# Transposing the rounded rows by DMA instead of on TensorE, between two ternary layers

**Trace summary.** One profiled execution on the slowest core, in us unless ns is written; L12 is line 12 of the kernel. 1 busy time (PEld: TensorE's weight loads), 2 busy tenths in 40 slices (PEclk: granted clock), 3 DMA queues, 4 the chain that ended last, 5 costly groups with the idle time before them and its releaser, 6 DMA issues.

```text
span 1655.6 us, 19005 instructions; the slowest of 8 cores (1637.6 to 1655.6 us)
## 1 busy us (share of the span) xinstructions
PE 1363.6 (82%) x6466; PEld 608.7 (37%) x6466; DVE 1008.9 (61%) x902; ACT 845.9 (51%) x736; POOL 59.3 (4%) x108
## 2 busy tenths in 40 slices
PE   1689997999999999987999585133999999999727
PEld 0344443443333333333434243121444444444303
DVE  3884546349999999832364678787434545421346
ACT  4543454249999999711154678888323223223231
POOL 0000001000000000000000000000001001011000
PEclk9899999999999999998999787555999999999868
DMA  9773867436666666298337844243647668659898
GB/s 295 242 240 132 242 206 238 138 112 196 201 199 192 195 197 203 88 230 158 64 70 197 203 147 146 101 164 135 222 152 250 233 229 280 228 168 292 280 288 256
DMA packets 97022, 323.33 MB, mean 195 GB/s; under 512 B 9488, under 2 KB 17680, under 8 KB 74080
## 3 DMA queue, kind: packets, MB, share of 16 engines
q1 hardware_dynamic: 56064, 224.41, 42.3%
q0 software_dynamic: 17024, 55.65, 14.2%
q10 hardware_dynamic: 23840, 42.07, 6.8%
HBM read 283.56 MB, written 56.62 MB: 205 GB/s over the span
## 4 chain that ended last, share of the span: by engine, by line
PE 49%; DMA 18%; issue 12%; DVE 12%; ACT 7%; SPq 1%; ACTq 1%; POOL 0%; DVEq 0%; POOLq 0%
PE pm L1077 20%; PE pm L919 11%; DMA zb<-S2sc 6%; PE pm L1003 5%; PE pm L1050 4%; DVE d L744 3%; PE pm L988 3%; DMA row<-S1sc 3%; DMA WgB<-Wg 3%; DMA xt<-x_sh 2%; PE pm L966 2%; DMA w1f<-w1blk 2%; DMA ssc<-sev 1%; ACT k2T L567 1%; PE pm L1065 1%
## 5 line engine op out<-in xcount | busy, mean ns | idle before, releaser
L1077 PE MATMUL pm<-sg,k2T 128*128 128x512 bf16 x2048 | 449.8, 383 | 41.9 <-ACT sg L604 40.5
L919 PE MATMUL pm<-sl,k1T 128*128 128x512 bf16 x2048 | 467.4, 385 | 12.8 <-ACT k1T L487 12.8
L1077 PEld LDWEIGHTS pm<-sg,k2T 128*128 128x128 bf16 x2048 | 201.8, 99 | 289.7 <-issue 53.2
L919 PEld LDWEIGHTS pm<-sl,k1T 128*128 128x128 bf16 x2048 | 196.1, 99 | 281.1 <-issue 66.7
L604 ACT ACTIVATE sg<-w2f 128x2048 bf16<-128x2048 f32 x62 | 118.3, 1909 | 238.2 <-PE pm L1077 231.0
L854 DVE TENSOR_REDUCE aw<-w2f 128x1 f32<-128x2048 f32 x64 | 145.7, 2285 | 139.1 <-DMA w2f<-w2blk 139.1
L1065 PE MATMUL pm<-eyeb_t,k2c 128*128 128x128 bf16 x512 | 54.7, 285 | 125.4 <-DVE k2c L846 97.1
L430 ACT ACTIVATE sl<-w1f 128x2048 bf16<-128x2048 f32 x64 | 121.1, 1901 | 19.8 <-DMA w1f<-w1blk 12.8
L1050 PE MATMUL pm<-WoB,yfB 128*128 128x512 bf16 x512 | 119.1, 397 | 10.5 <-ACT sev L547 9.5
L1003 PE MATMUL pm<-xnT_ow,WgB 128*128 128x512 bf16 x512 | 116.4, 387 | 13.6 <-DMA WgB<-Wg 13.6
L630 DVE TENSOR_REDUCE aw<-w1f 128x1 f32<-128x2048 f32 x48 | 109.2, 2276 | 0.1
(11 more groups left out here) (109 smaller groups left out, 1302.5 us busy)
## 6 DMA issues: line engine op xcount, KB each, us to landing
w1f<-w1blk SPq DMA_DIRECT2D x80, 1024.0 KB, 7.2
w2f<-w2blk SPq DMA_DIRECT2D x64, 1024.0 KB, 5.2
S1sc<-ev ACTq DMA_DIRECT2D x128, 256.0 KB, 5.0
row<-S1sc SPq DMA_DIRECT2D x32, 1024.0 KB, 7.4
w2f<-w2blk POOLq DMA_DIRECT2D x16, 1024.0 KB, 9.7
xt<-x_sh POOLq DMA_DIRECT2D x8, 1024.0 KB, 7.4
WgB<-Wg POOLq DMA_DIRECT2D x16, 512.0 KB, 9.1
WoB<-Wo POOLq DMA_DIRECT2D x4, 2048.0 KB, 24.7
```

The costliest lines, as they stand in the source:

```text
L919: m = e.matmul(bank(n % 4), k1T[:, k * TOWN + t * 128:k * TOWN + (t + 1) * 128], sl_of(ib)[:, k * 512:(k + 1) * 512], start=(k == 0), stop ...
L1077: m = e.matmul(bank(t), k2T[t][:, ic * 128:(ic + 1) * 128], sg2[q % 4][:, c * 512:(c + 1) * 512], start=(ic == 0), stop=(ic == 63))
```

**Timings so far.**

- time, median of 3 runs: 1652.72 us (1651.62 to 1671.26)
- profiled execution: 1657.18 us, span of its slowest core 1655.6 us
- busy share of TensorE / VectorE / ScalarE: 82% / 61% / 51%
- TensorE transposes (L1065): 54.7 us, x512
- granted TensorE clock, 927 to 1026 us: 0.79 to 0.84
- granted TensorE clock, 1026 to 1154 us: 0.50 to 0.55
- DMA share, 1026 to 1124 us: 0.36 to 0.39

**Task.**

```python
xn = layernorm(x)
s = attn(xn)                    # recurrent state, gate; ends with y_full @ Wo
def bit_linear(x, w, b, dim):   # every row: normalize, round to -128..127
    x_norm = x / sqrt(mean(x*x) + 1e-6) * dim**-0.5
    scale = 127 / max(abs(x_norm), 1e-5)
    x_q = clip(round(x_norm * scale), -128, 127) / scale
    return x_q @ (sign(w) * mean(abs(w))).T + b
h = gelu(bit_linear(xn, w1, b1, 2048))     # 8192 columns
g = silu(bit_linear(h, w2, b2, 8192))      # 2048 columns
out = x + s * g
```

**Patch.** Both halves of every tile are now scaled alike: VectorE takes quarters 0 and 2, ScalarE quarters 1 and 3 (before, ScalarE took part from tile 4 on). VectorE rounds whole quarters of 2048 columns to bf16, into a k2T buffer that is not yet in use (for the last tile, into four buffers of its own). SyncE then issues one transposing DMA for each quarter, 512 KB, into k2T; a tile's transposes are issued in turn with the next tile's row loads, and a tile's first one waits until the tile before is transposed whole. TensorE's transposes and ScalarE's copies are gone. The Wo groups stand on TensorE without anything in between, and ScalarE evicts eight in each of the first four tiles: after the scaling in tile 0, four of them among the Gelus in tiles 1 to 3. GpSimd's loads of Wo blocks 2 and 3 move behind the statistics of tiles 0 and 1.

```diff
@@ -192,7 +192,7 @@
 
         b1B = sb("b1B_t", 6 * KB, INNER, F32)
         row = sb("row", 102 * KB, INNER, F32)
-        k2c = [sb(f"k2c{i}", (134 + 2 * i) * KB, 1024, BF16) for i in range(2)]
+        k2s = [sb(f"k2s{i}", at * KB, 2048, BF16) for i, at in enumerate((134, 138, 102, 106))]
         sev = [sb("sev0", 138 * KB, 512, F32), sb("sev1", 140 * KB, 512, F32), sb("sev2", 4 * KB, 512, F32)]
         WoB = [sb("WoB0", 142 * KB, 16 * 512, BF16), sb("WoB1", 190 * KB, 16 * 512, BF16)]
         k2T = ([sb(f"k2T{i}", (38 + 16 * i) * KB, INNER, BF16) for i in range(4)]
@@ -244,7 +244,7 @@
         row_in = [S(f"row_in{i}") for i in range(4)]
         z_done, ge_done, sq2_done, mx_done = S("z_done"), S("ge_done"), S("sq2_done"), S("mx_done")
         hst, pw2_done = S("row_stat"), S("pw2_done")
-        q1_done, q2_done, tp_done, tev_done = S("q1_done"), S("q2_done"), S("tp_done"), S("tev_done")
+        q1_done, q2_done, k2T_in = S("q1_done"), S("q2_done"), S("k2T_in")
         wo_in = [S(f"wo_in{i}") for i in range(2)]
         wo_done, sev_done = S("wo_done"), S("sev_done")
         s_out = [S(f"s_out{i}") for i in range(3)]
@@ -288,6 +288,12 @@
         def x_ready(v):
             return (xf_in[v % 4], 16 * (v // 4 + 1)) if v < 24 else (x8_in[v - 24], 16)
 
+        def k2_place(t, c):
+
+            if t == 7:
+                return k2s[c][:]
+            return k2T[(1, 2, 3, 6, 5, 6, 7)[t]][:, c * 2048:(c + 1) * 2048]
+
         def gate_banks(c):
             return pm[:, 3072:4096] if c % 2 else pm[:, 0:1024]
 
@@ -315,7 +321,7 @@
 
         def wo_of(t):
 
-            return range((0, 10, 18, 25, 32)[min(t, 4)], (10, 18, 25, 32, 32)[min(t, 4)])
+            return range(8 * min(t, 4), 8 * min(t + 1, 4))
 
         def wo_bank(u):
             return bank((0, 1, 2, 3, 6, 7)[u % 6])
@@ -352,14 +358,31 @@
             e.wait_ge(sgn1, 64)
             e.wait_ge(abs1, 48)
             e.wait_ge(resum1, 16)
+            def turn_rows(t, c):
+
+                if c == 0 and t >= 1:
+                    e.wait_ge(k2T_in, 16 * 4 * t)
+                if t == 4 and c == 0:
+                    e.wait_ge(wo_done, 32)
+                e.wait_ge(q2_done, 4 * t + c + 1)
+                e.dma_start_transpose(out=k2T[t].rearrange("p (k r) -> p k r", r=128)[:, 16 * c:16 * c + 16, :],
+                                      in_=k2_place(t, c)).then_inc(k2T_in, 16)
+
             for t in range(8):
                 for c in range(4):
                     if t >= 1:
-                        e.wait_ge(q2_done, 8 * (t - 1) + 2 * c + 2)
+                        e.wait_ge(q2_done, 4 * (t - 1) + c + 1)
                     e.dma_start(out=row[:, c * 2048:(c + 1) * 2048].rearrange("p (b i) -> p b i", b=4),
                                 in_=S1_hbm[t, 4 * c:4 * c + 4].rearrange("b p i -> p b i")).then_inc(row_in[c], 16)
+                    if t >= 1:
+                        turn_rows(t - 1, c)
 
             e.wait_ge(z_done, 32)
+            for i in range(3):
+                e.dma_start(out=w2f[i][:], in_=w2_hbm[ORDER2[i][0]]).then_inc(w2_in[i], 16)
+            for c in range(4):
+                turn_rows(7, c)
+
             def b2_load(db):
                 e.dma_start(out=b2B[db % 2][:], in_=b2B_hbm[:, db * 512:(db + 1) * 512]).then_inc(b2_in[db % 2], 16)
 
@@ -394,13 +417,12 @@
                 e.dma_start(out=out_hbm[(v % 8) * 128:(v % 8 + 1) * 128, (v // 8) * 512:(v // 8 + 1) * 512],
                             in_=zb[v % 6][:]).then_inc(o_out[v % 6], 16)
 
-            for i in range(PLACE2[48]):
-                if i >= 3:
-                    e.wait_ge(sgn2, SIGNS2[i - 3])
-                    e.wait_ge(abs2, SUMS2[i - 3])
+            for i in range(3, PLACE2[48]):
+                e.wait_ge(sgn2, SIGNS2[i - 3])
+                e.wait_ge(abs2, SUMS2[i - 3])
                 e.dma_start(out=w2f[i % 3][:], in_=w2_hbm[ORDER2[i][0]]).then_inc(w2_in[i % 3], 16)
                 if i == 8:
-                    e.wait_ge(q2_done, 64)
+                    e.wait_ge(q2_done, 32)
                     for j in range(3):
                         e.wait_ge(s_out[j], 16 * (11, 11, 10)[j])
                     b2_load(0)
@@ -555,6 +577,9 @@
                     rc = row[:, c * 2048:(c + 1) * 2048]
                     e.wait_ge(z_done, n + 1)
                     e.activation(out=rc, in_=rc, func=AF.Gelu).then_inc(ge_done, 1)
+                    if 1 <= t < 4 and c % 2:
+                        for u in us[c - 1:c + 1]:
+                            wo_evict(u)
                 for c in range(4):
                     n = 4 * t + c
                     e.wait_ge(ge_done, n + 1)
@@ -562,31 +587,24 @@
                         e.wait_ge(sq2_done, n)
                     if c == 0 and t >= 1:
                         e.wait_ge(hst, 6 * t)
-                    if c == 0 and t == 4:
-                        e.wait_ge(wo_done, 32)
-                    e.activation(out=k2T[t][:, 0:2048], in_=row[:, c * 2048:(c + 1) * 2048], func=AF.Square,
+                    e.activation(out=k2s[0][:], in_=row[:, c * 2048:(c + 1) * 2048], func=AF.Square,
                                  accum_out=hs[:, c:c + 1]).then_inc(sq2_done, 1)
                 if t == 7:
                     for q in range(2):
                         e.wait_ge(w2_in[q], 16)
                         e.activation(out=sg2[q][:], in_=w2f[q][:], func=AF.Sign).then_inc(sgn2, 1)
-                for u in us:
+
+                e.wait_ge(hst, 6 * t + 6)
+                e.wait_ge(mx_done, 4 * t + 4)
+                if t == 0:
+                    e.wait_ge(magic_set, 1)
+                for c in (1, 3):
+                    rc = row[:, c * 2048:(c + 1) * 2048]
+                    e.wait_ge(sq2_done, 4 * t + 4)
+                    e.activation(out=rc, in_=rc, func=AF.Identity, scale=hs[:, 13:14],
+                                 bias=magic[:, 0:1]).then_inc(q1a_done, 1)
+                for u in us if t == 0 else us[4:]:
                     wo_evict(u)
-                if t >= 4:
-
-                    e.wait_ge(hst, 6 * t + 6)
-                    e.wait_ge(mx_done, 4 * t + 4)
-                    if t == 4:
-                        e.wait_ge(magic_set, 1)
-                    for c in (1, 3):
-                        rc = row[:, c * 2048:(c + 1) * 2048]
-                        e.wait_ge(sq2_done, 4 * t + 4)
-                        e.activation(out=rc, in_=rc, func=AF.Identity, scale=hs[:, 13:14],
-                                     bias=magic[:, 0:1]).then_inc(q1a_done, 1)
-                for p in range(8):
-                    n = 8 * t + p
-                    e.wait_ge(tp_done, n + 1)
-                    e.activation(out=k2T[t][:, p * 1024:(p + 1) * 1024], in_=bank_bf(4 + n % 2), func=AF.Copy).then_inc(tev_done, 1)
 
 
             def silu(v):
@@ -598,7 +616,7 @@
                     i = PLACE2[q]
                     e.wait_ge(*w2_ready(i))
                     if q < 4:
-                        e.wait_ge(q2_done, 64)
+                        e.wait_ge(k2T_in, 16 * 32)
                     else:
                         e.wait_ge(f2_done, 8 * (q - 3))
                     e.activation(out=sg2[q % 4][:], in_=w2f[i % 3][:], func=AF.Sign).then_inc(sgn2, 1)
@@ -833,18 +851,27 @@
                 e.wait_ge(hst, 6 * t + 6)
                 for c in range(4):
                     rc = row[:, c * 2048:(c + 1) * 2048]
-                    if t >= 4 and c % 2:
-                        e.wait_ge(q1a_done, 2 * (t - 4) + c // 2 + 1)
+                    if c % 2:
+                        e.wait_ge(q1a_done, 2 * t + c // 2 + 1)
                     else:
                         e.tensor_scalar(out=rc, in0=rc, scalar1=hs[:, 13:14], scalar2=MAGIC, op0=ALU.mult,
                                         op1=ALU.add).then_inc(q1_done, 1)
-                        e.wait_ge(q1_done, 4 * t + c + 1 if t < 4 else 16 + 2 * (t - 4) + c // 2 + 1)
-                    for p in range(2):
-                        n = 8 * t + 2 * c + p
-                        if n >= 2:
-                            e.wait_ge(tp_done, n - 1)
-                        e.tensor_scalar(out=k2c[p][:], in0=row[:, (2 * c + p) * 1024:(2 * c + p + 1) * 1024],
-                                        scalar1=MAGIC, scalar2=None, op0=ALU.subtract).then_inc(q2_done, 1)
+                        e.wait_ge(q1_done, 2 * t + c // 2 + 1)
+                    if c == 0 and t == 3:
+                        e.wait_ge(wo_done, 24)
+                    if c == 0 and t == 4:
+                        e.wait_ge(wo_done, 32)
+                    if c == 0 and t == 5:
+                        e.wait_ge(k2T_in, 16 * 16)
+                    if c == 0 and t == 6:
+                        e.wait_ge(wo_done, 32)
+                    if c == 0 and t == 7:
+                        for j in range(3):
+                            e.wait_ge(s_out[j], 16 * (11, 11, 10)[j])
+                    if c == 2 and t == 7:
```

(26 more changed lines are left out.)

**Outcome.** Run time went up by 4.6%.

The changed kernel takes 1734.62 us (median) where the kernel before takes 1655.24 us on the same chip: ratio 1.0457, interval 1.0386 to 1.0527. The profiled execution took 1733.92 us, its slowest core 1732.3 us. The stage from the first scaling of a row tile to the first matmul of the second layer grew from 308.7 to 385.4 us, +76.7 us; the two profiled spans, 1655.6 and 1732.3 us, differ by the same 76.7 us, so on balance nothing of it lies elsewhere.

What follows compares the result with a forecast made beforehand. Between the two large matmul layers (308.7 us) no engine is full; each tile's serial chain bounds. Terms: -28 + 12 + 4 = -12 us, or -30 if transposes hide; taken as -20, giving 1632 us, range 1590 to 1700.

Steps and rivals of the forecast that it cites:

- the price of the transposes in the queue: SyncE's queue, transposes behind row loads: last quarter 6 to 9 us later, half absorbed; six tiles lose 2 us each, 12 us.
- existing slack: Row loads of a tile: with the shorter rounding, it absorbs about half of the last quarter's 6 to 9 us delay.
- The gain in the first two tiles: Tiles 0 and 1, with transposes and evictions out of the chain: from 50 to about 36 us each, worth 28 us.
- 36 us: Time forecast for each of the first two tiles, which took 50 us each before the change.
- The rounding: End of each tile's chain, where VectorE waited for transposes between: rounding should shrink by about 2 us per tile.
- The tail: Before the second layer: the last tile's transposes end perhaps 4 us later than TensorE's did.
- The way named for the other side: SyncE's queue: a transpose holding it 6 us or more adds over 10 us per tile, about 1700 us; slower by over 2%: 0.28.
- The figure of 1700: Kernel time if transposes hold SyncE's queue 6 us or more, from 8 x 8 us net; also the range's upper end.
- the lower end, 1590: Fastest kernel time in the forecast range, in us; the summed terms reached -30 us if the transposes hide.

**Why the prediction was wrong.**

The prediction was 1632 us, 20 us faster, with 1590 to 1700 as its range; the kernel takes 1734.6 us, a ratio of 1.0457.

**The main cause.** The change puts each 512 KB transpose into SyncE's queue between two row loads of the next tile, and every tile waits for its last row load. Three transposes stand ahead of it. In the late tiles (4 to 6) each holds SyncE for 5 to 7 us, the quarters of rows arrive 6.4 us apart on average instead of 2.6 to 2.7, and a tile takes 42 to 44 us instead of 32.6. With the same transposes in the same queue, but all four row loads ahead of them, the transposes ran while VectorE and ScalarE worked on the rows, a late tile took 31 to 35 us and the kernel 1657.8 us, 0.9987 of the kernel before: the order alone is worth 77 us. With the transposes left out altogether it took 1641.5 us, so they cost 93 us where the change put them and 16 us behind the rows.

**The step that failed: the price of the transposes in the queue, put at 2 us per tile.** The prediction put a transpose at 2 to 3 us of transfer, an estimate with no row behind it, so the last quarter of rows at 6 to 9 us late. It let existing slack and the shorter rounding absorb about half of that, and entered 2 us for each of six tiles, 12 us in all; half of 6 to 9 us is 3 to 4.5, so by its own terms the entry should have been 18 to 27. The transfer was about right: the last tile's four transposes, alone in the DMA engines, took 12.1 us, 3.0 each, and between row loads one added 3.6 us (some 6.3 between the quarters of tile 6 against 2.7 without transposes). The slack was not there. In the kernel before, VectorE was already waiting for the last two quarters of a late tile when they came; in tile 6:

```profile
1088.66 2.35 DVE L811 SCALAR_TENSOR_TENSOR row<-row,a1col,b1B_t 128x2048 f32<-128x2048 f32 x1 [0.39 <-DMA row<-S1sc]
1091.26 2.35 DVE L811 SCALAR_TENSOR_TENSOR row<-row,a1col,b1B_t 128x2048 f32<-128x2048 f32 x1 [0.24 <-DMA row<-S1sc]
```

A load that the engine already waits for, however shortly, has nothing to spare. So three transposes, 3 x 3.6 = 10.8 us, went to the tile almost whole: tile 6 took 43.2 us for 32.6, 10.6 more, although its rounding was shorter; against the kernel without transposes, where it took 31.0 us, they cost it 12.2. Rows and transposes could not go side by side either: in the changed kernel the 16 DMA engines were busy for 0.97 of the 25 us in which the rows of tile 6 and the transposes of tile 5 were under way. Tiles 2 to 7 together, tail included, lost 71.6 us where the prediction had 16.

**What in a transpose is dear.** With plain copies of the same 512 KB in the same places the kernel took 1679.7 us, without any transposes 1641.5 us. So 38 us are the bytes between the rows, and 55 us more the transposing. Giving the rows a queue of their own, ScalarE's, helped less than the order: late tiles of 35.5 to 41.9 us, the kernel at 1712.1 us, which includes the stores of s held up behind the rows there.

**The gain in the first two tiles, forecast at 28 us: right in kind, too large, and then lost.** Tile 0 did fall from 50.2 to 32.2 us. 12.2 of these 18 us are the statistics, which no longer wait behind a weight load on GpSimd; VectorE's wait for them, before and after:

```profile
878.34 0.21 DVE L826 TENSOR_SCALAR a1col<-hs 128x1 f32<-128x1 f32 x1 [13.06 <-POOL hs L1157]
```

```profile
864.34 0.21 DVE L844 TENSOR_SCALAR a1col<-hs 128x1 f32<-128x1 f32 x1 [0.82 <-POOL hs L1173]
```

But tile 1 rose from 49.9 to 72.9 us, and the two tiles together lost 5 us. Even without transposes tile 1 took 56.8 us, so that the two tiles then gained 11 us, not 28. I had not followed where the loads of Wo blocks 2 and 3 go: onto the row loads of tiles 1 and 2. With the transposes and those loads both left out, tile 1 took 44.7 us; what remains above 36 us stands, by the trace alone, with ScalarE's evictions and their stores ahead of the Gelus, and no run shows it. In the changed kernel, transposes kept, leaving the loads out gave 54.0 us for tile 1 and 1718.2 us for the kernel.

**The rounding, forecast 2 us shorter per tile: right.** Scaling and rounding of a late tile take 7.5 us instead of 10.2 (1126.42 to 1133.9 after, 1106.08 to 1116.23 before), and without transposes a late tile takes 31.0 us instead of 32.6.

**The tail, forecast 4 us: right.** From the last rounding to the first matmul of the second layer it is 7.0 us (1222.0 to 1229.1), where it was 2.8 (1151.3 to 1154.1), so 4.2 us longer.

**The way named for the other side was the one that came.** It said that the kernel is slower, at about 1700 us, if a transpose holds the queue for 6 us or more and adds over 10 us to each tile. Late tiles did about as much, 9 to 11 us each. Tiles 1 to 3 lost more, 13 to 23 us; the loads of Wo blocks 2 and 3 are 19 us of that in tile 1, 3.5 in tile 2 and nothing in tile 3, and what else made them long was not separated. The figure of 1700 was not cleanly worked out: 8 x 8 us on top of 1652.7 is 1717, above the range, and 1693 if the forecast gain of 28 us and tail of 4 are counted in. Nor does any term lead to the lower end, 1590: the largest gain named is 30 us.

**What to carry to other kernels.**

Before a DMA is put into a queue that feeds a serial chain, look at whether the consumer waits for the loads now. Where it does, if only for 0.2 to 0.4 us as here, the loads have no slack: the time of the new transfers ahead of the last load goes to the chain, and "off the engines" is not off the path. Where it does not wait, slack has still to be measured, from the landing of the load to its use. Issue what the chain waits for first and what can land later behind it; here that order was worth 77 us with nothing else changed. It was worth more than a second queue, too: in tiles 5 and 6, where that queue carried row loads alone, a tile took 37.9 and 35.5 us, with the order 32.3 and 31.1. And where a change moves a large load away from one wait, follow it to the transfers that it meets next.

**What the runs showed of the hardware.**

- A transposing DMA of 512 KB from SBUF to SBUF costs the DMA engines two to three times what a plain copy does: between row loads it added about 3.6 us here, a copy of the same bytes 1.3 to 1.8 (4.0 to 4.5 us between scalings against 2.7). Alone, the last tile's four landed 12.1 us after the first was issued (1216.6 to 1228.7), 3.0 us each or 173 GB/s, start and gaps included; with the rows first, the engines moved 209 GB/s while only transposes were under way (1094.0 to 1098.6 us), 2.5 us each. 1 MB of rows every 2.7 us is 388 GB/s. The Trainium skill, "Advanced Engine Details and Errata", section "X-Bar Transpose (TRN2)", says that transposing DMAs are as fast as regular ones and expects 350 to 400 GB/s; the runs here do not agree.
- The page of the profile counts 76,048 packets under 512 B after and 9,488 before: 66,560 more, 2,080 for each of the 32 transposes. With plain copies in their place it counts 10,000.
- The instruction that issues a transpose holds SyncE's queue while rows are under way ahead of it: 5.1 to 7.2 us in the late tiles; 12.4, 18.7 and 16.4 us beside a Wo load, where the same three took 9.1, 8.4 and 5.2 us with that load left out. With no rows between them four were issued in 9.7 us. A plain copy as the first of a tile was issued in 0.47 us (the transpose there in 5.1 to 5.6), and those behind it, with more transfers ahead of them, in 0.7 to 4.0 us in the late tiles.
- Taking the transposes off TensorE left it idle from the last Wo group on, at a granted clock of 0.50, that is 1.2 GHz; before, with transposes, the clock there was 0.50 to 0.55, and in both kernels the first several matmuls of the second layer came 0.43 us apart: nothing was lost there.
